# Second attention with fp32 scores on row groups of TensorE and paired maxima, all maxima ahead of the exponentials

**Profiler page.** The page is one execution under the profiler, slowest core; times in us unless marked ns, Lnnn a source line. Parts: engine busy times, 40 slices in busy tenths (PEclk is TensorE's granted clock), DMA queues, the critical chain, the costliest instruction groups (busy, mean ns, idle before and its releaser), DMA issues.

```text
span 399.4 us, 8349 instructions
## 1 busy us (share of the span) xinstructions
PE 323.5 (81%) x3386; PEld 207.9 (52%) x3386; DVE 271.1 (68%) x667; ACT 197.5 (49%) x330; POOL 36.2 (9%) x52
## 2 busy tenths in 40 slices
PE   1899999988999889777978668569676776879797
PEld 1386977868797687424444535344223232333444
DVE  6845767768676875797864948967763655667673
ACT  1448575746556464450363695846330330644360
POOL 3000310101011010100003344200000000000000
PEclk9999999999999999996999898986986887999999
DMA  7960000000000000000000000000000000000002
GB/s 229 317 216 2 2 4 0 3 2 2 3 2 3 2 2 3 3 0 0 0 2 0 2 1 2 2 4 0 2 0 3 1 0 4 1 0 2 26 2 79
DMA packets 7341, 9.26 MB, mean 23 GB/s; under 512 B 1300, under 2 KB 6164, under 8 KB 7304
## 3 DMA queue, kind: packets, MB, share of 16 engines
q1 hardware_dynamic: 7304, 8.74, 6.8%
HBM read 7.59 MB, written 1.05 MB: 22 GB/s over the span
## 4 chain that ended last, share of the span: by engine, by line
PE 52%; DVE 31%; ACT 10%; issue 4%; DMA 1%; SPq 1%; POOL 0%; DVEq 0%; ACTq 0%; POOLq 0%
PE bank L375 13%; DVE nmx L1276 7%; PE bank L498 6%; PE bank L510 5%; PE bank L615 5%; PE bank L466 3%; PE bank L626 3%; DVE scratch L1177 2%; DVE region L1185 2%; PE bank L602 2%; PE bank L367 2%; PE bank L400 2%; PE bank L578 2%; PE bank L545 2%; DVE st L951 2%
## 5 line engine op out<-in xcount | busy, mean ns | idle before, releaser
L903 ACT ACTIVATE scratch<-bank 128x1024 f32<-128x1024 f32 x32 | 31.7, 1025 | 55.2 <-PE bank L602 55.2
L1276 DVE TENSOR_REDUCE nmx<-bank 128x2 f32<-128x512 f32 x64 | 40.1, 680 | 19.4 <-PE bank L578 19.3
L498 PE MATMUL bank<-xnT,W 128*128 128x512 f16 (+1 forms) x192 | 43.4, 379 | 2.0 <-DVE scratch L1177 1.9
L578 PE MATMUL bank<-region 96*128 96x256 bf16 x128 | 24.3, 295 | 19.7 <-DVE nmx L1276 16.5
L375 PE MATMUL bank<-xnT,Wq 128*128 128x128 f32 x256 | 32.4, 280 | 4.5 <-DVE scratch L1127 4.5
L375 PEld LDWEIGHTS bank<-xnT,Wq 128*128 128x128 f32 x256 | 29.9, 192 | 7.4 <-DVE scratch L1127 7.0
L375 PE MATMUL bank<-xnT,Wk 128*128 128x128 f32 x256 | 32.2, 280 | 1.4 <-ACT scratch L801 1.3
L375 PEld LDWEIGHTS bank<-xnT,Wk 128*128 128x128 f32 x256 | 30.5, 195 | 4.8 <-ACT scratch L801 3.9
L498 PEld LDWEIGHTS bank<-xnT,W 128*128 128x128 f16 (+1 forms) x192 | 18.3, 100 | 25.8 <-issue 7.7
L510 PE MATMUL bank<-W,region 128*128 128x256 f16 x192 | 26.3, 285 | 5.1 <-DVE region L1185 5.0
L578 PEld LDWEIGHTS bank<-region 96*128 96x128 bf16 x128 | 10.1, 101 | 38.6 <-DVE nmx L1276 30.7
(11 more groups left out here) (154 smaller groups left out, 605.0 us busy)
## 6 DMA issues: line engine op xcount, KB each, us to landing
Wk<-in_wk SPq DMA_DIRECT2D x1, 1024.0 KB, 7.9
Wq<-in_wq SPq DMA_DIRECT2D x1, 1024.0 KB, 8.0
out<-Xe SPq DMA_DIRECT2D x8, 128.0 KB, 1.7
region<-in_w1t SPq DMA_DIRECT2D x1, 704.0 KB, 8.4
region<-in_w2t SPq DMA_DIRECT2D x1, 704.0 KB, 8.9
region<-in_w3t SPq DMA_DIRECT2D x1, 640.0 KB, 9.0
Xe<-in_x SPq DMA_DIRECT2D x4, 128.0 KB, 2.2
Xe<-in_x SPq DMA_DIRECT2D x1, 512.0 KB, 4.7
```

The lines of the kernel that those rows point to most:

```text
L498: last = nc.tensor.matmul(bank[0:r, up_bank(g) + j, :], w[:, k, m * P:m * P + r], xp[:, k, c * HT:(c + 1) * HT], start=(k == 0 and part == ...
L578: last = nc.tensor.matmul(bank[:, a % 2, h2 * T:(h2 + 1) * T], qkT[0:SK, 2 * g + h2, k0 + qt * P:k0 + (qt + 1) * P], qkT[0:SK, QH + g, k0: ...
L903: nc.scalar.activation(prob[:, u % SLOTS, :, :].rearrange("p k n -> p (k n)"), bank[:, b0:b0 + 2, :].rearrange("p a n -> p (a n)"), ACT.Ex ...
L1276: nc.vector.tensor_reduce(nmx[:, a // 8, 2 * g:2 * g + 2], bank[:, a % 2, :].rearrange("p (h k) -> p h k", h=2), AX_X, ALU.max, negate=Tru ...
```

**Starting point.**

| | us |
|---|---|
| Median of 2 runs | 406.22 (404.07 to 408.37) |
| Profiled execution | 401.22, span 399.4 |
| Busy: TensorE, weight loads, VectorE, ScalarE, GpSimd | 323.5, 207.9, 271.1, 197.5, 36.2 |
| Mean granted TensorE clock of the span | 0.944 |
| Granted clock at 240 to 250, 260 to 270, 270 to 280, 300 to 310, 320 to 330 us | 0.83, 0.84, 0.69, 0.68, 0.84 |
| First q, k, v projection | starts at 210.0 |

**Task.**

```python
h = layernorm(x)                                   # x: 4 x 256 x 256, fp32
q = rope((h @ wq).reshape(4, 256, 16, 16))
k = rope((h @ wk).reshape(4, 256, 8, 16))
v = (h @ wv).reshape(4, 256, 8, 16)
s = einsum('bhsd,bhtd->bhst', q, repeat(k, 2)) / sqrt(16)
s = s + 0                                          # maximum(block mask, causal mask): 0, as all blocks are kept
x = x + softmax(s) @ repeat(v, 2) @ wo
```

**Patch.** The bf16 split and its stacks go. The rotated q and k are written by VectorE into a padded fp32 layout in which four heads (j) lie in four row groups of 32 partitions after the transposition: 16 rows of data, one row for the negated maximum (queries) or 1.0 (keys), and zeros. Scores are fp32 matmuls over 32 partitions; neighbouring matmuls use different row groups and different banks. The cosine product moves from VectorE to GpSimd. A row unit is a pair: four heads in two banks, and one VectorE reduction of 1,024 elements. All 32 pairs stand ahead of the first score of the softmax (`PAIRS_EARLY = B * PAIRS`; `PAIR_UNITS` is empty). Maxima are turned on VectorE in blocks of 32, tile by tile, and 16 small DMAs for each tile set them into the queries' rows. The exponentials take 512 elements instead of 1,024, from three banks in turn. P·V and the output projection share one bank, 7, so that P·V of the next sequence waits for the residual of the one before.

```diff
-PARTS = 6
-SK = PARTS * HD
-SM = SK + 3
 VT = 2 * HD
+QB, KB = QH // 4, VH // 4
+RT = QB + KB
...
-        qkT = region[0:SM, :].bitcast(BF16).rearrange("p (h t) -> p h t", t=NTOK)
+        qT = region[:, 2 * HID:2 * HID + QB * NTOK].rearrange("p (r t) -> p r t", r=QB)
+        kT = region[:, 2 * HID + QB * NTOK:].rearrange("p (r t) -> p r t", r=KB)
...
-        stk = scratch[:, 0:3, :].rearrange("p a n -> p (a n)").bitcast(BF16)[:, 0:2 * PARTS * QK]
-        stk = stk.rearrange("p (a h s d) -> p a h s d", a=2, s=PARTS, d=HD)
+        rot = scratch[:, 0:2, 0:RT * P]
...
+        nmx = sb("nmx", [P, NT, 32])
+        nmT = sb("nmT", [P, NT, 32])
...
-        ROWS = TT * VH
-        ROWS_EARLY = ROWS + 4
+        PAIRS = VH
+        PAIRS_EARLY = B * PAIRS
+        PAIR_UNITS = [u for u in range(UNITS) if u % 3 < 2][:B * PAIRS - PAIRS_EARLY]
         TURN_AT = UNITS - 2
 
-        def rows_at(t):
-
-            return range(4 * (t - 3), 4 * (t - 2)) if t >= 3 else ()
-
-        def next_row(u):
-
-            return min(B * ROWS, ROWS_EARLY + 2 * u)
+        def pairs_at(t):
+
+            return range(4 * (t - 2), 4 * (t - 1) if t + 1 < NT else PAIRS_EARLY) if t >= 2 else ()
+
+        def pairs_in(u):
+
+            return [PAIRS_EARLY + i for i, v in enumerate(PAIR_UNITS) if v == u]
+
+        def pair_of(p):
+
+            return p // PAIRS, p // 4 % 2, p // 2 % 2, p % 2
...
-            sp.dma_start(Wob[:, :, :], chunks(bwo)).then_inc(w_att, 16)
+            for j in range(4):
+                sp.dma_start(Wob[j * VT:(j + 1) * VT, :, :],
...
             for b in range(B):
-                sp.wait_ge(sems["mT_in"], b + 1)
-                for part in range(3):
-                    sp.dma_start(qkT[SK + part:SK + part + 1, 0:QH, b * T:(b + 1) * T],
-                                 mT[part * QH:(part + 1) * QH, b, :]).then_inc(sems["row_parts"], 16)
+                for t in range(b * TT, (b + 1) * TT):
+                    sp.wait_ge(sems["nmT_in"], t + 1)
+                    for k in range(4):
+                        for j in range(4):
+                            sp.dma_start(qT[j * VT + HD:j * VT + HD + 1, :, t * P + k * 32:t * P + (k + 1) * 32],
+                                         nmT[k * 32 + j * QB:k * 32 + (j + 1) * QB, t, :]
+                                         ).then_inc(sems[f"row_parts{b}"], 16)
...
+            def turn_qk(t):
...
+                    pe.wait_ge(sems["qT_in"], t)
+                    pe.wait_ge(sems["kT_in"], t)
+                else:
                     pe.wait_ge(sems["res_in2"], NT)
...
-                for j in range(3):
-                    if t and j < 2:
-                        pe.wait_ge(sems["qT_in"], 2 * (t - 1) + j + 1)
-                    elif t:
-                        pe.wait_ge(sems["kT_in"], t)
-                    pb = bank[0:SK, 4 + j, :].bitcast(BF16)
-                    for h in range(8):
-                        last = nc.tensor.transpose(
-                            pb[:, h * P:(h + 1) * P],
-                            stk[:, t % 2, 8 * j + h, :, :].rearrange("p s d -> p (s d)"), identb[:, :])
-                    last.then_inc(sems["stk_ps"], 1)
-
-            def row_scores(a):
-
-                b, qt, g = a // 16, a // 8 % 2, a % 8
-                if a >= 2:
-                    pe.wait_ge(sems["max_in"], a - 1)
+                for r in range(QB):
+                    last = nc.tensor.transpose(bank[:, 6, r * P:(r + 1) * P],
+                                               rot[:, t % 2, r * P:(r + 1) * P], ident)
+                last.then_inc(sems["qT_ps"], 1)
+                for r in range(KB):
+                    last = nc.tensor.transpose(bank[:, 7, r * P:(r + 1) * P],
+                                               rot[:, t % 2, (QB + r) * P:(QB + r + 1) * P], ident)
+                last.then_inc(sems["kT_ps"], 1)
+
+            def row_pair(p):
+
+                b, qt, half, pair = pair_of(p)
+                if p >= 2:
+                    pe.wait_ge(sems["max_in"], p - 1)
                 else:
                     pe.wait_ge(sems["xT3_in"], 2 * KC)
-                if a and a % ROWS == 0:
-                    pe.wait_ge(sems["mT_in"], a // ROWS)
                 k0 = b * T
-                pe.wait_ge(sems["qT_in"], 2 * TT * (b + 1))
+                pe.wait_ge(sems["qT_in"], TT * (b + 1))
                 pe.wait_ge(sems["kT_in"], TT * (b + 1))
-                for h2 in range(2):
-                    last = nc.tensor.matmul(bank[:, a % 2, h2 * T:(h2 + 1) * T],
-                                            qkT[0:SK, 2 * g + h2, k0 + qt * P:k0 + (qt + 1) * P],
-                                            qkT[0:SK, QH + g, k0:k0 + T], start=True, stop=True)
+                for i in range(2):
+                    for j in (2 * pair, 2 * pair + 1):
+                        rows = slice(j * VT, (j + 1) * VT)
+                        last = nc.tensor.matmul(bank[:, 2 * (p % 2) + j % 2, i * T:(i + 1) * T],
+                                                qT[rows, 2 * half + i, k0 + qt * P:k0 + (qt + 1) * P],
+                                                kT[rows, half, k0:k0 + T], start=True, stop=True)
                 last.then_inc(sems["row_ps"], 1)
 
-            def turn_max(b):
-                pe.wait_ge(sems["nm3_in"], b + 1)
-                pb = bank[0:3 * QH, 0, :].bitcast(BF16)
-                for qt in range(TT):
-                    last = nc.tensor.transpose(pb[:, qt * P:(qt + 1) * P],
-                                               nm3[:, qt, :, :].rearrange("p s h -> p (s h)"), identb[:, :])
-                last.then_inc(sems["mT_ps"], 1)
-
             def scores(u):
...
 
-                b, g = u // VH, u % VH
-                pe.wait_ge(sems["row_parts"], 48 * (b + 1))
-                if u == 0:
-                    pe.wait_ge(sems["unit_rows"], NT)
-                if u >= 2:
-                    pe.wait_ge(sems["prob_in"], u - 1)
+                w, kt, pair = u // GROUP, u // 2 % 2, u % 2
+                b, half = w // 2, w % 2
+                pe.wait_ge(sems[f"row_parts{b}"], 16 * 16 * TT)
                 k0 = b * T
-                for kt in range(TT):
-                    dst = bank[:, 2 + 2 * (u % 2) + kt, :].rearrange("p (h q) -> p h q", h=2)
-                    last = nc.tensor.matmul(dst, qkT[:, QH + g, k0 + kt * P:k0 + (kt + 1) * P],
-                                            qkT[:, 2 * g:2 * g + 2, k0:k0 + T], start=True, stop=True)
-                last.then_inc(sems["sc_ps"], 1)
+                for i in range(2):
+                    s, j = 2 * u + i, 2 * pair + i
+                    if s >= 3:
+                        pe.wait_ge(sems["prob_in"], s - 2)
+                    rows = slice(j * VT, (j + 1) * VT)
+                    dst = bank[:, 4 + s % 3, :].rearrange("p (h q) -> p h q", h=2)
+                    nc.tensor.matmul(dst, kT[rows, half, k0 + kt * P:k0 + (kt + 1) * P],
+                                     qT[rows, 2 * half:2 * half + 2, k0:k0 + T],
+                                     start=True, stop=True).then_inc(sems["sc_ps"], 1)
 
             def values(w):
 
                 b, hw = w // 2, w % 2
-                pe.wait_ge(sems["prob_in"], GROUP * (w + 1))
+                pe.wait_ge(sems["prob_in"], 2 * GROUP * (w + 1))
                 pe.wait_ge(sems["v_in"], TT * (b + 1))
-                if w >= 2:
-                    pe.wait_ge(sems["oq_in"], w - 1)
+                if w:
+                    pe.wait_ge(sems["oq_in"], w)
+                if w and hw == 0:
+                    pe.wait_ge(sems["res_in3"], TT * b)
...
-                        last = nc.tensor.matmul(bank[j * VT:(j + 1) * VT, 6 + w % 2, :],
-                                                vo[:, b * TT + kt, hw * GROUP + j, :],
-                                                prob[:, (GROUP * w + j) % SLOTS, kt, :],
+                        last = nc.tensor.matmul(bank[j * VT:(j + 1) * VT, 7, :],
+                                                vo[:, b * TT + kt, 2 * j + hw, :],
+                                                prob[:, (GROUP * w + 2 * kt + j // 2) % SLOTS, j % 2, :],
                                                 start=(kt == 0), stop=(kt == TT - 1))
                 last.then_inc(sems["pv_ps"], 1)
 
-            def project_o(b, rows):
...
                 pe.wait_ge(sems["oT_in"], 2 * (b + 1))
-                pe.wait_ge(sems["max_in"], rows)
                 for qt in range(TT):
                     for k in range(KC):
-                        last = nc.tensor.matmul(bank[:, 1, qt * D:(qt + 1) * D],
+                        last = nc.tensor.matmul(bank[:, 7, qt * D:(qt + 1) * D],
                                                 oT[:, b % 2, k, qt * P:(qt + 1) * P], Wob[:, k, :],
                                                 start=(k == 0), stop=(k == KC - 1))
...
@@ -643,27 +640,18 @@
                     turn(3, 1, 0, "xT3_ps")
                 if t + 2 < NT:
```

(247 more changed lines are left out.)

10 lines of the change are left out of this document (removed).

**Predicted.** VectorE's maxima were to take 47 us from 231 us, to a first exponential near 278 us; then a TensorE-sized stage of 62 us, ending at 340 instead of 350 us: 10 to 13 us off, 394 us (380 to 416).

**Outcome.** Change in run time: +3.6%.

| | before | after |
|---|---|---|
| Median, us | 404.63 (401.31 to 408.37, 10 runs) | 424.32 (416.48 to 426.4, 11 runs) |
| Ratio to before | | 1.0363, 95% interval 1.0269 to 1.0456 |
| Profiled span, us | 399.4 | 420.7 |
| Mean granted TensorE clock | 0.944 | 0.882 |
| First to last start of an exponential, us | 270.8 to 352.5 (81.7) | 292.7 to 370.9 (78.2) |

The kernel became slower. The runs of one kernel fall into a fast and a slow state, and the ratio compares fast runs alone, while eight of the eleven runs behind the median after are slow ones, so that the medians lie 4.9% apart. Of the 21.3 us between the two spans, 21.9 are the later first exponential, the exponentials take back 3.5, and the rest behind the last one (49.8 against 46.9 us) adds 2.9.

A forecast was written before the change was run, and what follows sets the result against it.

The forecast's parts named there:

- strongest rival: Exponential stage: row groups don't overlap or TensorE stays at lower clock; stage 90 us or more, total 420 us; slower, chance 0.18.
- Instruction sizes: Second attention: paired maximum 1.2 us, 64 exponentials of 0.59 us each, 128 small transfers of maxima about 0.6 us issue each.
- Row groups overlap: Score products on TensorE: two row groups at once, as P·V's four column groups do; four units' scores cost 3.4 us.
- First exponential at 278 us: Second attention: maxima from about 231 us, 47 us with rotations and gaps; first exponential near 278 us, 7 us later.
- Exponential stage of 62 us: Behind the maxima: TensorE takes 6.1 us per four units, times eight 49 us; 62 us with handovers and some lower clock.

**Why the prediction was wrong.**

**The outcome.** Forecast were 394 us (380 to 416); measured were 424.32 against 404.63 us in the medians, and a ratio of 1.0363. The forecast had named this side as its strongest rival (TensorE at the lower clock, 420 us) and gave it too little weight. That its 420 us come near is in part chance: it put the exponential stage at 90 us or more, measured are 78.2, and the first exponential at 278 us, measured is 292.7.

**Main cause.** With all maxima ahead of the first exponential, each of the two stages holds fp32 score products of one kind alone, which go in turn through few banks (four for the maxima, three for the scores) and largely at the lower clock (granted 0.50 from 270 to 300 us, 0.66 to 0.84 in the windows from there to 370); so the maxima delay the first exponential, and the exponentials, freed of them, hardly get faster. The first exponential starts at 292.7 instead of 270.8 us, and the exponentials take 78.2 instead of 81.7 us. Three edits, each alone, undo it. With 20 pairs ahead and twelve between the exponentials the kernel took 399.53 us; with the maxima all ahead, but five banks for the scores instead of three, 399.16 us; with the maxima all ahead and scores held in bf16, 393.49 us. Each lies below the 404 to 406 us of the kernel before it was measured against. No run combines these edits. The order turned a gain into a loss, since everything else in the change, with 20 pairs ahead, is 1.1% faster than before (interval 0.9836 to 0.9941); but it does so only with three banks for the scores, as the same order with five gives the same gain (ratio 0.9876).

**Instruction sizes: right.** A paired maximum was put at 1.2 us and takes 1.22; 64 exponentials of 0.59 us take 0.60 each; the 128 small transfers, put at 0.6 us of issue each (the twelve of the maxima before took 0.59 in the median), are issued from 244.0 to 322.7 us in 0.57 us each and are named in no wait for the scores in the change's trace.

**Row groups overlap: right.** The forecast went by the column groups of P·V. One after another, its eight products of 512 columns would take 6.9 us at the full clock (an estimate: eight times twice the 0.43 us of 256 columns). In the kernel before they took 1.85 us at a granted clock of 1.00, and the first four of their sixteen pieces all start at 281.2 us: the four column groups run at once. So do the row groups. At the full clock the four row products of a pair take 1.06 us together (with two filler products behind each of the last 16 pairs), where one product of 256 columns takes 0.43 us (four of the projection in 1.73 us, kernel before, at a granted clock of 1.00). In the change's own trace the eight products of two pairs, on all four row groups, take 1.09 us at the full clock (245.0 us).

**First exponential at 278 us: mis-sized, it was 292.7.** The first maximum was put at 231 us and starts at 238.9; the maxima were put at 47 us and take 53.8 up to the first exponential. In the last part of them, with the projections done, the granted clock is 0.50, and a pair takes 1.70 us and not VectorE's 1.22: half a round of 2.10 us of products, 1.24 of maximum and 0.06 between them, as two pairs share the four banks. With the 1.06 us of products at the full clock the same half round would be 1.18 us (an estimate), and VectorE would set the rate. Ahead of the maxima, the projection of one tile takes 3.78 us at a granted clock of 0.62 (230 to 240 us), and 1.91 later at 1.00; and the steps of the normalisation take longer beside GpSimd's products (4.7 us for nine of them, last section). These two are part of the 7.9 us by which the first maximum is late; the rest stays open.

**Exponential stage of 62 us: the step that failed, it was 78.2.** The sum took a group of four units as TensorE's throughput at full clock, 6.1 us, and some handover. Two things were left out. The scores go through three banks in turn, so a bank's round of product, exponential and handover sets the rate: at the lower clock an fp32 product of 512 columns takes 1.7 us (an estimate: four times 0.43, for twice the columns at half the clock; P·V, too, takes 3.57 us at 0.50 and 1.85 at 1.00), and with 0.6 us of exponential and some 0.3 us between them (an estimate: the record of a piece lasts 1.06 us there, 0.2 more than half of 1.7, and the chain has 0.04 us behind an exponential) a third of it is about 0.87 us; measured are 0.91 us a score (eleven in 10.03 us at a granted clock of 0.50). With five banks instead of three, the twelve scores ahead of the first P·V took 9.0 instead of 11.4 us at the same clock; then, at the full clock, it is 0.49 us a score (eight in 3.95 us), and the stage takes 54.9 us. There the sum is nearly borne out: 3.95 us of scores and 1.85 of P·V for a group, where 3.4 and 1.85 were put. And the clock was taken as mostly full, where it was granted at 0.50 to 0.84 from 290 to 370 us. From 310 to 340 us it was 0.67 to 0.84 here, with scores through three banks, P·V and projection alone, and 0.98 to 1.00 with fillers over all rows, with unread row pairs beside the scores, or with scores through five banks; at the start of the exponentials each of these three stood at 0.50 as well. With 20 unread pairs of products beside the scores the clock was 1.00 from 310 us on, and the exponentials took 67.2 us, 11 us less than without that work.

The two levels of the clock are in this trace, as P·V at 1.85 us (324.35) and at 3.57 (302.16, granted 0.50). That dense work by itself lifts the clock was the author's idea, and no run shows it: a TensorE whose records fill all of 290 to 300 us was still granted 0.50 there.

**What stays open.** The shares of the clock and of the banks in the lost time are separated in part: at the same lower clock, five banks took the first twelve scores from 11.4 to 9.0 us; and through the same three banks, with 20 pairs more but mostly at the full clock, the exponentials took 67.2 instead of 78.2 us. Over the whole stage five banks changed both, and why the clock rose with them is not shown. With fillers over all 128 rows the clock reached 1.00 from about 310 us on, and the time stayed at 426.81 us: the fillers take 1.08 of each 3.46 us themselves, and what more they cost by standing between the units was not measured. Why the clock fell at about 268 us in the maxima stays open; the last projection to q, k and v had ended at 258.8 us.

**What to carry to other kernels.**

Before a phase that feeds two engines in turn is split into two phases, ask what would still run beside each half: in this kernel, where TensorE's products set the time, row products beside the scores were worth more than an emptied VectorE (399.53 against 424.32 us). Size a product that passes through a few banks by its round (product at the clock the stage will get, consumer, handovers) divided by the banks, and not by TensorE's throughput alone. When buffers come free by a reordering, as the four banks of the maxima did here, give them to the stage that waits.

**What the runs showed that was not expected.**

Small steps of VectorE took longer beside products of GpSimd. Timeline of the kernel after (start, duration, engine):

```profile
223.65 1.00 POOL L1354 TENSOR_TENSOR scratch<-scratch,cf 128x384 f32<-128x384 f32 x1 [3.14 <-ACT scratch L846]
223.76 0.91 DVE L939 TENSOR_TENSOR na<-ny 128x4 f32<-128x4 f32 x1
...
225.97 0.16 DVE L939 TENSOR_TENSOR na<-ny 128x4 f32<-128x4 f32 x1
226.03 0.99 POOL L1354 TENSOR_TENSOR scratch<-scratch,cf 128x384 f32<-128x384 f32 x1
226.16 0.87 DVE L941 SCALAR_TENSOR_TENSOR na<-na,nv 128x4 f32<-128x4 f32 x1
```

A VectorE step on four elements takes 0.16 us while GpSimd is idle, and 0.91 us when GpSimd has just begun a product: both end at about 224.66 us, and the next such two at about 227.0. What holds the step up is not shown. The kernel before has such long steps too, but fewer (two of nine, 0.64 and 0.61 us): the nine steps on three such lines ahead of the maxima take 4.7 us of VectorE now and took 2.4 before. Moving the cosine product to GpSimd, off VectorE, so came back as some 2.3 us in VectorE's chain of small steps ahead of the maxima.

And added work made a stage shorter: 20 pairs of products more, and the exponentials took 67.2 instead of 78.2 us, at a granted clock of 1.00 from 310 us on.
